# Macaron layer on one core: expert layout of the FFN units, 64-query score halves, 64-row fast-weight tiles, two load queues

**Profiler page.** One profiled execution on the slowest core, in us unless ns is written; L12 is line 12 of the kernel. 1 busy time (PEld: TensorE's weight loads), 2 busy tenths in 40 slices (PEclk: granted clock), 3 DMA queues, 4 the chain that ended last, 5 costly groups with the idle time before them and its releaser, 6 DMA issues.

```text
span 291.2 us, 6463 instructions
## 1 busy us (share of the span) xinstructions
PE 270.2 (93%) x2304; PEld 220.3 (76%) x2304; DVE 212.8 (73%) x644; ACT 138.4 (48%) x416; POOL 145.4 (50%) x206
## 2 busy tenths in 40 slices
PE   0698999999999999989599999999999989999996
PEld 0475878988788879875387777878986878787885
DVE  4464549778588849965957799888885986768862
ACT  1448368225362454277758531634455515742410
POOL 5319638644058615781982028845852349423130
PEclk9999999999999999999979999999999999999999
DMA  6999900000000000000000000000000000000001
GB/s 189 351 391 360 417 12 2 1 2 0 3 0 20 0 3 2 1 18 2 0 2 2 2 0 2 19 2 1 2 0 3 0 2 1 20 0 2 2 18 54
DMA packets 6286, 13.93 MB, mean 48 GB/s; under 512 B 2112, under 2 KB 4288, under 8 KB 6256
## 3 DMA queue, kind: packets, MB, share of 16 engines
q1 hardware_dynamic: 6256, 13.54, 13.0%
HBM read 12.49 MB, written 1.05 MB: 46 GB/s over the span
## 4 chain that ended last, share of the span: by engine, by line
PE 77%; DVE 9%; ACT 7%; issue 3%; DMA 2%; SPq 1%; DVEq 0%
PE GU L854 25%; PE DN L865 11%; PE SC L929 8%; PE X L887 5%; PE PT L938 5%; PE PT L950 3%; PE X L1017 3%; PE Y L889 3%; PE TR L974 3%; DMA pT<-expand_dram 2%; PE X L1001 2%; PE X L989 2%; PE Y L1023 2%; PE TR L896 1%; DVE fb L651 1%
## 5 line engine op out<-in xcount | busy, mean ns | idle before, releaser
L854 PE MATMUL GU<-fxT,wff 128*128 128x128 f32 x704 | 89.6, 281 | 2.9 <-DVE fb L652 2.7
L854 PEld LDWEIGHTS GU<-fxT,wff 128*128 128x128 f32 x704 | 83.8, 194 | 8.7 <-DVE fb L652 4.9
L396 POOL TENSOR_TENSOR fh<-fb,coefx 128x256 f32<-128x256 f32 x44 | 32.7, 748 | 63.8 <-DVE fb L652 47.2
L472 ACT ACTIVATE fth<-GU 128x256 f32<-128x256 f32 x44 | 16.8, 383 | 62.3 <-PE GU L854 62.2
L865 PE MATMUL DN<-wff,fh 128*128 128x256 f32 x176 | 44.3, 385 | 0.0
L865 PEld LDWEIGHTS DN<-wff,fh 128*128 128x128 f32 x176 | 31.1, 190 | 5.0 <-issue 1.7
L651 DVE SCALAR_TENSOR_TENSOR fb<-fth,GU 128x256 f32<-128x256 f32 x44 | 18.4, 418 | 21.7 <-ACT fth L472 20.6
L929 PE MATMUL SC<-kT,qTm 32*128 32x128 f32 (+1 forms) x256 | 29.5, 348 | 0.6 <-DVE nmax L720 0.6
L929 PEld LDWEIGHTS SC<-kT,qTm 32*128 32x128 f32 x256 | 19.3, 184 | 7.8 <-issue 4.2
L938 PE MATMUL PT<-ident,pS 128*128 128x128 f32 x128 | 20.0, 280 | 1.9 <-ACT oS L556 1.8
L542 ACT ACTIVATE pS<-SC,nmax 128x128 f32<-128x128 f32 x64 | 18.3, 372 | 7.2 <-DVE nmax L730 6.1
(11 more groups left out here) (153 smaller groups left out, 520.8 us busy)
## 6 DMA issues: line engine op xcount, KB each, us to landing
wff<-wff_dram SPq DMA_DIRECT2D x11, 768.0 KB, 10.3
xs<-x_dram SPq DMA_DIRECT2D x4, 256.0 KB, 9.0
out<-xs SPq DMA_DIRECT2D x8, 128.0 KB, 1.7
par<-par_dram SPq DMA_DIRECT2D x1, 806.0 KB, 8.8
wqkv<-wqkv_dram SPq DMA_DIRECT2D x1, 780.0 KB, 7.3
pT<-expand_dram SPq DMA_DIRECT2D x1, 264.0 KB, 5.8
mask<-mask_dram SPq DMA_DIRECT2D x1, 256.0 KB, 8.9
wo<-wo_dram SPq DMA_DIRECT2D x1, 256.0 KB, 11.9
```

The lines of the kernel that those rows point to most:

```text
L396: pool.tensor_tensor(heads(fh[:, m % 3], 2, P), heads(fb[:, m % 2], 2, P), coefx[:, 2 * i:2 * i + 2, t * P:(t + 1) * P], ALU.mult).then_in ...
L472: act.activation(fth[:, m % 2], GU[:, 0:D], ACT.Tanh, scale=0.5).then_inc(fth_ready, 1)
L854: mm = pe.matmul(GU[:, (2 * g + a) * P:(2 * g + a + 1) * P], wff[:, 2 * i + a, (2 * g + k) * P:(2 * g + k + 1) * P], fxT[:, t, k * P:(k + ...
```

**Timings so far.**

| measured | value |
|---|---|
| median of 3 runs | 292.55 us (292.26 to 292.68) |
| profiled execution | 293.1 us, span of the trace 291.2 us |
| TensorE matmul busy | 270.2 us (93%) |
| TensorE weight load busy | 220.3 us (76%) |
| VectorE busy | 212.8 us (73%) |
| GpSimd busy | 145.4 us (50%) |
| ScalarE busy | 138.4 us (48%) |
| TensorE in the chain that ended last | 77% |
| granted TensorE clock, mean | 0.994 |

**Task.**

```python
x = x + 0.5 * ffn(layernorm(x))          # only the first 256 tokens are changed
x = x + attn(layernorm(x))
x = x + 0.5 * ffn(layernorm(x))
# ffn: 16 experts of width 176, four of them per token
#   out[tok] += topk_weight * ((silu(x Wg_e^T) * (x Wu_e^T)) Wd_e^T)
# attn: q, k, v = split(x Wqkv^T)
#   16 heads of width 16, rope, softmax over the last 128 keys: (j <= i) & (i - j < 128)
#   plus, per each of 4 heads of width 64 and each chunk of 128 tokens (a recurrence):
#     gate = k w0^T ; hpre = k w2^T ; dh = v w1
#     w0, w2, w1 += gradients * learned rates
#     out = (silu(q w0^T) * (q w2^T)) w1^T, then an rms norm
#   (attn_out + ttt) Wo^T
```

**Patch.** The expert columns are spread so that one partition row belongs to the same expert in all 22 blocks (8 rows for each expert); the coefficients then fit into one tile of 128 by 256, made by two f32 transposes and one ScalarE copy, and `expand`, its load and all but one of the `CX` steps go. In the first units of the FFN, the gate and up products also use the two score banks. The scores of the second chunk become, per head, two products of 64 queries by the 192 keys that the window can reach. Ta becomes products of 64 weight rows for each head, the two heads of a pair into two banks. ScalarE's queue issues the first small loads and batch 1. The step lists of all engines are reordered.

```diff
-            sp.dma_start(ident[:], ident_d).then_inc(l_ident, 16)
-            sp.dma_start(small[:], small_d).then_inc(l_small, 16)
-            sp.dma_start(idx_i[:], idx_d).then_inc(l_route, 16)
-            sp.dma_start(topw[:], topw_d).then_inc(l_route, 16)
             sp.dma_start(wff[:, 0:2, :], wff_d[:, 0:2, :]).then_inc(l_wff[0], 16)
-            sp.dma_start(expand, expand_d.bitcast(BF16)).then_inc(l_expand, 16)
-            sp.dma_start(xs[:, 1], x_d[1].rearrange("(t p) d -> p t d", p=P)).then_inc(l_x[1], 16)
...
+            act.dma_start(ident[:], ident_d).then_inc(l_ident, 16)
+            act.dma_start(idx_i[:], idx_d).then_inc(l_route, 16)
+            act.dma_start(topw[:], topw_d).then_inc(l_route, 16)
+            act.dma_start(small[:], small_d).then_inc(l_small, 16)
+            act.dma_start(xs[:, 1], x_d[1].rearrange("(t p) d -> p t d", p=P)).then_inc(l_x[1], 16)
...
 STEPS
     "pe": """
-        C CX CX CX CX G1 P1 F P2 F CX CX D CX CX CX F CX CX P4 F D PR F S D P3 F P1 S P2 S F T Ta V D T F P4
+        G1 C F P1 P2 F F D P4 F F F D F PR D S F P3 D P1 S P2 T D S F Ta V S T D F V D P4 D F T PR D D V S
...
     "dve": """
-        C G L G1 P1 L F R P2 F F N F N2 F G P1 S S F Z G1 P2 S F Ta F K F N F S Tb F S Tc1 N2 FE L L Tc2 P1
+        G G1 G C L L P1 R F P1 P2 F F F F N F F N2 S F S G1 Z S P2 F Ta F K S N F S Tb FE N2 L Tc1 P1 Tc2 S
...
+LATE = (4,)
+EARLY = 6
+        def gate_up(m):
+            return SC[:, (m % 3 - 1) * 512:(m % 3) * 512] if m < EARLY and m % 3 else GU[:]
...
@@ GpSimd, F
-                                       coefx[:, 2 * i:2 * i + 2, t * P:(t + 1) * P], ALU.mult).then_inc(h_ready, 1)
+                                       coefx[:, t * P:(t + 1) * P].unsqueeze(1).broadcast_to([P, 2, P]), ALU.mult).then_inc(h_ready, 1)
...
@@ TensorE, CX
-                    for a in range(2):
-                        i = 2 * n + a
-                        at = n % 2 * 512 + a * D
-                        mm = pe.matmul(SC[:, at:at + D], expand[:, i * P:(i + 1) * P],
-                                       coefT[:], start=True, stop=True)
...
+                        mm = pe.transpose(PT[:, t * P:(t + 1) * P], coef_e[:, t].rearrange("p e j -> p (e j)"), ident[:])
...
@@ TensorE, F
-                    if m >= 1:
+                    if m > EARLY:
                         pe.wait_ge(gated, m)
+                    elif m >= 3:
+                        pe.wait_ge(gated, m - 2)
...
@@ TensorE, S (second chunk)
-                        mm = pe.matmul(SC[:, at:at + w], qTm[rows, s, a % 2, c], kT[rows, KV_SLOT[b], c, 0:w],
-                                       start=True, stop=True)
+                        for half in range(2):
+                            q_cols = slice(64 * half, 64 * half + 64)
+                            k_cols = slice(64 * half, 64 * half + 192) if (n, u) != FIRST_FULL else slice(0, 2 * P)
+                            mm = pe.matmul(SC[q_cols, at + k_cols.start:at + k_cols.stop], qTm[rows, s, a % 2, c, q_cols],
+                                           kT[rows, KV_SLOT[b], c, k_cols], start=True, stop=True)
...
@@ TensorE, Ta
                     for p in range(NPAIR):
-                        pe.matmul(X[:, p * D:(p + 1) * D], fT[:, 2 + p], w02[:, old, p], start=True, stop=True)
-                    for p in range(NPAIR):
-                        mm = pe.matmul(Y[:, p * P:(p + 1) * P], fvT[:, p], w1oh[:, old, p], start=True, stop=True)
+                        for a in range(2):
+                            rows, own, at = slice(FD * a, FD * a + FD), slice(FD * a, FD * a + FD), a * 512 + p * 3 * FD
+                            pe.matmul(XY[:, at:at + 2 * FD], fT[rows, 2 + p], w02[rows, old, p, :, own], start=True, stop=True)
+                        for a in range(2):
+                            rows, own, at = slice(FD * a, FD * a + FD), slice(FD * a, FD * a + FD), a * 512 + p * 3 * FD
+                            mm = pe.matmul(XY[:, at + 2 * FD:at + 3 * FD], fvT[rows, p], w1oh[rows, old, p, own],
+                                           start=True, stop=True)
```

More of the change, by code:

```diff
@@ L37 @@
 F32 = mybir.dt.float32
-BF16 = mybir.dt.bfloat16
 I32 = mybir.dt.int32
@@ L62 @@
 ALTERNATE = (0, 2, 1, 3)
+FIRST_FULL = ([t for _, t in ORDER].index(1), 0)
 KV_SLOT = {1: 0, 0: 1, 2: 0, 3: 1}
@@ L83 @@
-        Tb V F S P4 Tc1 T PR D G1 S Tc2 P3 V P1 F T P2 S V Ta D T F D D D F V S O1 T F O2 Tb V F Tc1 S T O3
-        D P4 V PR S F Tc2 T P3 S V F T S Ta D D D V S O1 T D D Tb V S Tc1 D O2 T F V Tc2 T F V O3 T F V D O1
-        F O2 D O3 D D""",
-    "act": """
[L87 to L92, removed]
@@ L93 @@
-    "dve": """
-        C G L G1 P1 L F R P2 F F N F N2 F G P1 S S F Z G1 P2 S F Ta F K F N F S Tb F S Tc1 N2 FE L L Tc2 P1
[L95 to L99, removed]
+        G1 C F P1 P2 F F D P4 F F F D F PR D S F P3 D P1 S P2 T D S F Ta V S T D F V D P4 D F T PR D D V S
@@ new lines @@
+        Tb D T G1 Tc1 V P3 S Tc2 T P1 F O1 P2 O2 S V F T O3 Ta P4 D V F T S PR F V Tb D S T Tc1 F Tc2 P3 S V
+        P1 F O1 P2 T D D D S F Ta O2 D V F O3 T D V F P4 S T PR F V Tb F Tc1 D T Tc2 P3 V S O1 D D D O2 T O3
+        P1 S P2 S Ta S G1 V F T V P4 T F Tb V F Tc1 PR F Tc2 S P3 T F P1 V S T P2 O1 S Ta V D D O2 F O3 T D
+        D D F S V Tb T F Tc1 P4 V F PR T Tc2 D P3 S P1 V P2 O1 S O2 F T Ta S D V F T O3 D D D S V P4 Tb PR T
+        Tc1 G1 D F Tc2 V S P3 T F P1 S V P2 O1 S T F O2 Ta S V F T O3 D V D P4 T F PR V D S F Tb T S V Tc1 T
@@ new lines @@
+        D D P3 Tc2 S F O1 Ta S V O2 D O3 T F V T Tb F V Tc1 T F Tc2 D V F O1 D D O2 D O3 D""",
+    "act": """
+        G1 CX P1 F P2 Q F F F F F P4 N F PR F P3 P1 S S P2 T F Ta V Q N T E F V P4 S T PR F V S S T Tc1 G1 V
+        P3 Tc2 P1 F S P2 O2 V F Ta Q V S F P4 N PR F S V Tc1 Tc2 F P3 P1 V F S P2 Q F T Ta S O2 V S E F T F
+        V P4 T N F V S PR F Tc1 T Tc2 P3 V S O2 T P1 P2 G1 Ta V S S T V F N Q T P4 F V F S Tc1 PR F Tc2 P3 T
+        S V P1 F S P2 Ta E S O2 V F F V Q N F V P4 Tc1 S PR Tc2 P3 F P1 V S P2 S F Q O2 Ta V N F S V P4 PR
+        Tc1 G1 S F V Tc2 P3 P1 F S V P2 T F Ta Q S O2 V T F N S E V T P4 F PR V S S T V Tc1 S F P3 Tc2 F S
+        Ta O2 V V F S F V Tc1 F Tc2 V F O2""",
@@ new lines @@
+    "dve": """
+        G G1 G C L L P1 R F P1 P2 F F F F N F F N2 S F S G1 Z S P2 F Ta F K S N F S Tb FE N2 L Tc1 P1 Tc2 S
+        Tc3 T O1 F L S P2 F O3 T Ta F T N S F Tb S N2 Tc1 P1 T F Tc2 S Tc3 F O1 Z P2 S F Ta F O3 K F S N F
+        Tb N2 Tc1 F Tc2 S Tc3 O1 FE L O3 P1 L S G P1 G1 S P2 Ta F S F Tb N F L Tc1 N2 F S Tc2 Tc3 S T F O1 Z
+        S Ta K F P2 T O3 F S Tb T F N P1 Tc1 N2 Tc2 T Tc3 S F O1 L S P2 T F S Ta T O3 G N F Tb G1 S Tc1 T N2
+        F FE Tc2 P1 S T Tc3 F S O1 Z S P2 F Ta O3 N F S K F S Tb S N2 Tc1 F T Tc2 S Tc3 F O1 Ta T S F T Tb
+        O3 F Tc1 T F Tc2 Tc3 O1 F O3 FE""",
@@ L100 @@
     "pool": """
-        R G L L F P2 Q F NR F N G F F F P2 Q F NR F Ta N F F F L L Tc2 F F F P2 Q Ta NR N F F F Tc2 P2 F F Q
-        Ta F N F F NR L Tc2 P2 L L Q Ta NR N G Tc2 F F P2 Ta F Q F NR N F F Tc2 L F P2 Q F Ta F G NR N Tc2 F
-        F F P2 Ta F Q NR F N F Tc2 F F Ta F F Tc2 F F F""",
+        R G G L F L P2 Q F F NR F F N F F F P2 Q F NR F Ta F N L Tc2 F P2 Q NR Ta F F L N Tc2 F F F P2 Q F
+        NR Ta F N F F F Tc2 L L G Q P2 Ta F NR N L F F Tc2 P2 F F Ta Q F NR N Tc2 F F F P2 Q F NR Ta G N F L
@@ L104 @@
+        Tc2 F F P2 Q F NR Ta F F N F Tc2 Ta F F F F Tc2 F""",
 }
@@ L130, with build @@
 SCHEDULE = {engine: number(engine, kinds) for engine, kinds in STEPS.items()}
-def build(nc, x_d, wff_d, wqkv_d, wo_d, w02_d, w1_d, idx_d, topw_d, par_d, ident_d, mask_d, small_d, expand_d,
-          out_d):
+def build(nc, x_d, wff_d, wqkv_d, wo_d, w02_d, w1_d, idx_d, topw_d, par_d, ident_d, mask_d, small_d, out_d):
     ctx = ExitStack()
@@ L152, in build @@
         small = sb("small", [P, 48 + 2 + E])
-        identb = sb("identb", [P, P], BF16)
         mask = sb("mask", [P, 4 * P])
@@ L167, in build @@
         idx_i = sb("idx_i", [P, 2, TOPK], I32)
-        idx_f = sb("idx_f", [P, 2, TOPK])
         topw = sb("topw", [P, 2, TOPK])
@@ L171, in build @@
         coef = sb("coef", [P, 2, E])
[L172 to L175, removed]
+        coef_e = sb("coef_e", [P, 2, E, P // E])
+        coefx = sb("coefx", [P, 2 * P])
         fst = sb("fst", [P, 2, 6])
@@ L225, in build @@
         pT = sb("pT", [P, 2, 2, 512])
-        expand = pT[:].rearrange("p a b c -> p (a b c)").bitcast(BF16)[0:3 * E, 0:FT * P]
         rinv = sb("rinv", [P, H])
@@ L253, in build @@
         TR = bank("TR")
-        X = bank("X")
-        Y = bank("Y")
+        XY = bank("XY", n=1024)
+        X, Y = XY[:, 0:512], XY[:, 512:1024]
         add_mask, before_mask = mask[:, 0:P], mask[:, P:2 * P].bitcast(I32)
@@ L265, in build @@
         l_route, l_par, l_small, l_ident, l_mask = (sem(n) for n in ("l_route", "l_par", "l_small", "l_ident", "l_mask"))
-        l_wqkv, l_wo, l_expand, l_init = (sem(n) for n in ("l_wqkv", "l_wo", "l_expand", "l_init"))
```

(115 more changed lines are left out.)

**Outcome.** Change in run time: -4.8%.

The kernel took 278.95 us (median of 4 runs, 278.08 to 279.54) against 292.52 us before: ratio 0.9516, 95% interval [0.9496, 0.9536], faster by 13.6 us. All runs told here are fast ones but two of the ten that the change's code took in the old order (295.81 and 296.09 us), which are left out.

What follows compares the result with a forecast made beforehand. The prediction took TensorE to bound the kernel. Its terms, 5 + 2.9 + 3 + 1 = 12 us, were cut to 9.5 us, giving 283.0 us with a range of 279.0 to 288.5 us.

Steps and rivals of the forecast that it cites:

- TensorE bounds the kernel: Whole kernel: TensorE matmuls are busy 270.2 of 291.2 us, so a removed matmul gains most of its busy time.
- Start, 5 us: Kernel start: taking the norm statistics first moves the first FFN product from 12.99 us to near 8 us, 5 us gained.
- Coefficient products, 2.9 us: TensorE products spreading the coefficients: 22 are busy 4.5 us; the fourteen not counted in the start's gain give 2.9 us.
- Ta, 3 us: Ta products, 13.5 us: two row groups can run side by side but weight loads double, so 3 us gained.
- Scores, 1 us: Second chunk's scores: 256 instructions of 192 columns at 67 ns make 17.1 us against 18.1, 1 us gained.
- The feared case: Score halves do not overlap, each costing 141 ns: 18 us more, 303 us; chance of slower by over 0.2%: 0.06.
- Keeping four fifths of the sum: Whole kernel: of the 12 us sum 9.5 us is kept, as VectorE and weight transfers take some back.

**Why the prediction was wrong, point by point.**

The main cause of the measured outcome is the new order of the steps, together with TensorE work that it lets turn into time. With the expert layout alone the kernel took 291.25 us (0.76 points of gain, in hundredths of the time before). With the new order, two queues and six early FFN units on top, but the old score and Ta products, it took 283.97 us (2.3 points more, 6.7 us). The narrow products bring the last 1.8 points, 5.2 us, to 278.95 us. The same products and layout in the old order, with three early units, took 293.27 us, no faster than the kernel before (ratio 1.0003).

The queues are not what made the order pay: with all loads back on one queue the kernel took 277.90 us, no slower than 278.95 us. The six early units were not taken apart from the order, and which of its many moves counts most was not tried. The traces of the layout alone and of the new order with the same products (spans of 289.8 and 282.2 us) show the difference spread out. TensorE's idle time fell by 3.8 us: by 0.5 us in the first 36 us, by 1.5 us from 124 to 160 us and by 1.9 us behind that, while from 36 to 124 us it rose by 0.2 us. The six early units have all run by 31 us, so by themselves they can have won little of this. Its busy time fell by 3.8 us too. The granted clock, which had fallen in the middle to a mean of 0.95 from 124 to 160 us, stayed at 1.00 there; at 36 us x 0.05 that is an estimated 1.8 us of the busy time at most. The stretch without FFN products shrank from 28.2 us in the kernel before to 9.5 us, but only part of the gain lies there.

- **"TensorE bounds the kernel, so a matmul that goes is worth most of its busy time."** True in the new order: with the full-width scores put back the kernel took 283.28 us, about 4 us more for 3.8 us of busy time. Not true in the old order: there 4.2 us less busy time from the layout gave 2.2 us, and with the narrower products and three early units on top the kernel was slower again (ratio 1.0003 against 0.9924). In its trace TensorE waited where other engines set the pace, and the granted clock fell to 0.50. With 13 useless products put into these waits, the clock stayed at 1.00 and the kernel took 289.07 us, 4.1 us less by the ratios. The prediction did not see this.
- **Start, 5 us from a first FFN product near 8 us.** This step failed. The product started at 12.77 us, 0.2 us sooner than before, as the coefficients ahead of it wait for a 33 KB constant. That constant took 8.6 us to land from ScalarE's queue, issued 1 us behind the first weight load, and 2.6 us before, issued ahead of it. With all loads back on one queue the product started at 8.31 us, but the kernel took 277.90 us, which can't be told from 278.95 us: TensorE then waited for weights. So even the start that was forecast was worth 0.7 us in that run by the ratios, and under 2 us by their intervals, not 5. The Trainium skill, "DMA: Bandwidth & Descriptors", section "Issuing engines are not separate DMA queues", says that transfers from different issuing engines run on the same 16 DMA engines and interleave; the late constant is what that would look like, though no run here separates it from other causes.
- **Coefficient products, 2.9 us for the 14 of 22 behind the start.** The size was near: all the products, with their transposes, went from 4.9 us of busy time to 0.7 us. Their worth was not: with the layout alone the kernel gained 2.2 us, and its first FFN product started 1.7 us sooner (11.32 us instead of 12.99 us). The third FFN pass began 1.7 us sooner too, so the products that went between the two brought next to nothing.
- **Ta, 3 us.** This term was mis-sized: 13.5 us of busy time became 13.0 us. With the old Ta products put back beside the old scores, the ratio went from 0.9648 to 0.9694, 1.3 us, which the intervals do not separate. The forecast took the overlap of row groups over from the scores. A 128-column instruction of 64 rows took 7.5/64 = 117 ns, against 127 ns for one of 128 rows in the FFN (89.6/704), so the two row groups hardly ran side by side. What holds them back was not tried. The Trainium skill, "TensorEngine Tiling (Array Packing)", section "Theoretical Speedup", gives up to 2 times for a dimension of 64; this trace shows far less.
- **Scores, 1 us.** This term was mis-sized the other way: 18.1 us became 14.3 us. The forecast scaled the 45 ns of a product with 32 output rows by columns to 67 ns for 192; measured were 55 ns, with two row groups and two column halves. The feared case, halves that do not overlap and cost 141 ns each, did not come.
- **Keeping four fifths of the sum.** This step failed as well. Behind the start the reordered step lists had no term, and the sum was cut by a fifth for what VectorE and the weights would take back; measured, the order with its queues and early units was the largest single part of the gain, 6.7 us. The terms that failed and the term that was missing nearly cancelled. That 283.0 us was only 4 us off is luck.

**What to carry to other kernels.**

When a fixed order of steps runs on several engines, price an edit in the stretch where it acts: a matmul taken out of a stretch that other engines pace can be worth little (here 2.2 us for 4.2 us of busy time), and where TensorE's clock falls in the waits, time is lost. Look for waits that other work could fill, here those of the FFN products for VectorE (5.6 us with the layout alone, 0.5 us in the new order) and the 28 us without FFN products, and reorder before making products narrower. A second load queue need not bring a small tensor sooner: see when the tensor that the first chain waits for lands, and what was issued ahead of it.

**What the runs showed of the hardware.**

Useless products sped a kernel up: 7.0 us of added TensorE work took 4.1 us off, by keeping the granted clock at 1.00. The kernel whose clock fell also scattered more, 291.37 to 295.47 us in eight runs; with the filler, on another chip, it was 288.84 to 289.16 us in four. A 33 KB load, the fourth on a second queue and issued 1 us after the first queue's 768 KB load, took 8.6 us to land.

The first FFN product is slow in every kernel here, 2.85 to 3.62 us. After the change its 16 instructions took 421 ns each, 3.62 us in all, against 275 ns and 1.95 us for a later unit. In the old order the product at a granted clock of 0.50 took the same 421 ns and 3.62 us. Yet the clock row reads 1.00 at the start; whether it misses a slow clock there, no run here shows.
